# A graph layer and an expert layer in one kernel: who adds bias times degree, and who makes the first norm's statistics

**Profile.** How to read it: one execution, slowest core, us unless ns; L and a number is a source line. 1 busy time by engine, 2 the same in 40 slices (tenths; PEclk the granted TensorE clock), 3 DMA queues, 4 the chain that set the end, 5 groups by cost and what they waited for, 6 DMA issues and landing times.

```text
span 421.8 us, 11713 instructions
## 1 busy us (share of the span) xinstructions
PE 404.5 (96%) x3381; PEld 395.5 (94%) x3381; DVE 327.0 (78%) x870; ACT 252.3 (60%) x604; POOL 290.7 (69%) x316
## 2 busy tenths in 40 slices
PE   8999999999999999988999999999999999999990
PEld 5899999999999999978899999999999999999990
DVE  5979888888888888877857778689677877786660
ACT  5854444444445555346477787667677776776660
POOL 5465888888888888867446766666666656666562
PEclk9999999999999999999999999999999999999997
DMA  7625774444444441137446554453253523221110
GB/s 262 228 102 200 251 251 151 152 152 151 152 152 152 150 152 53 51 103 241 134 119 203 151 181 138 110 194 95 88 192 100 173 69 121 85 88 37 48 53 3
DMA packets 40486, 57.86 MB, mean 137 GB/s; under 512 B 4734, under 2 KB 29182, under 8 KB 40448
## 3 DMA queue, kind: packets, MB, share of 16 engines
q1 hardware_dynamic: 29536, 35.22, 26.7%
q0 software_dynamic: 6624, 16.92, 11.2%
q10 hardware_dynamic: 4288, 5.25, 3.8%
HBM read 38.07 MB, written 20.62 MB: 139 GB/s over the span
## 4 chain that ended last, share of the span: by engine, by line
PE 39%; POOL 24%; issue 17%; DMA 10%; DVE 4%; POOLq 2%; SPq 2%; ACT 1%; DVEq 0%; ACTq 0%
PE ao_ps L610 15%; POOL expert_rows L1224 10%; POOL x L1216 8%; PE pj_ps L599 7%; DMA rt<-expert_rows 7%; PE pi_ps L599 7%; POOL rs L1197 3%; PE pi_ps L504 2%; PE zt_ps L589 2%; PE pj_ps L504 2%; DMA out<-y,tok 2%; PE ao_ps L525 2%; PE zt_ps L432 1%; DMA expert_rows<-filling 1%; POOL out L1175 1%
## 5 line engine op out<-in xcount | busy, mean ns | idle before, releaser
L1175 POOL DMA_INDIRECT out<-y,tok x72 | 75.5, 1049 | 68.0 <-DVE y L997 55.8
L1224 POOL DMA_INDIRECT expert_rows<-x,slot_i x64 | 68.7, 1074 | 18.4 <-issue 16.6
L980 DVE TENSOR_TENSOR hl_<-hr,hh 128x256 fp32r<-128x256 f32 x144 | 60.5, 426 | 18.3 <-ACT hh L768 12.1
L674 ACT ACTIVATE mj_h<-pj_ps,rs 128x264 fp32r<-128x264 f32 x64 | 30.8, 482 | 66.0 <-PE pj_ps L504 63.5
L765 ACT ACTIVATE hr<-pj_ps,b_t 128x256 f32<-128x256 f32 x72 | 34.2, 475 | 56.2 <-PE pj_ps L599 56.1
L525 PE MATMUL ao_ps<-mj_h,adj_h 128*128 128x264 f32 x256 | 64.9, 284 | 0.0
L525 PE MATMUL ao_ps<-mj_l,adj_h 128*128 128x264 f32 x256 | 64.9, 284 | 0.0
L1281 POOL TENSOR_TENSOR res<-rt,b_sb 128x512 f32<-128x512 f32 x33 | 42.8, 1298 | 13.4 <-DVE hl_ L980 8.8
L1216 POOL TENSOR_TENSOR x<-xin,mi 128x528 f32<-128x528 f32 x32 | 43.0, 1344 | 9.3 <-ACT xin L685 9.0
L525 PEld LDWEIGHTS ao_ps<-mj_h,adj_h 128*128 128x128 f32 x256 | 48.3, 189 | 0.0
L525 PEld LDWEIGHTS ao_ps<-mj_l,adj_h 128*128 128x128 f32 x256 | 48.2, 188 | 0.0
(11 more groups left out here) (186 smaller groups left out, 1344.6 us busy)
## 6 DMA issues: line engine op xcount, KB each, us to landing
rt<-expert_rows SPq DMA_DIRECT2D x38, 260.0 KB
xt<-x_t SPq DMA_DIRECT2D x16, 512.0 KB, 5.5
xin<-x SPq DMA_DIRECT2D x16, 512.0 KB, 4.0
stage<-L_ffn_W ACTq DMA_DIRECT2D x10, 512.0 KB, 4.3
stage<-L_ffn_W SPq DMA_DIRECT2D x6, 512.0 KB, 5.6
expert_rows<-filling SPq DMA_DIRECT2D x9, 260.0 KB, 2.6
out<-y,tok POOLq DMA_INDIRECT x72
stage<-adj_t SPq DMA_DIRECT2D x2, 512.0 KB, 7.0
```

Source lines behind the costliest of these rows:

```text
L674: act.activation(mj_h[b % 2][:, t, :], pj_ps[t % 2][:, 0:GX], ACT.Identity, scale=rs1[b % 2][:, t:t + 1]).then_inc(s_mjh, 1)
L980: dve.tensor_tensor(hl_[:, c, :], hr[:, c, :], hh[:, c, :].bitcast(F32), ALU.subtract).then_inc(s_hl, 1)
L1175: pool.indirect_dma_start(out=out_rows, out_offset=bass.IndirectOffsetOnAxis(ap=tokens.bitcast(U32), axis=0), in_=values, in_offset=None, ...
L1224: pool.indirect_dma_start(out=rows, out_offset=bass.IndirectOffsetOnAxis(ap=slot_i[b % 2][:, t:t + 1].bitcast(U32), axis=0), in_=x1[b % X1 ...
```

**Timings so far.**

| what | before |
| --- | --- |
| time, median of 3 runs | 424.25 us (423.19 to 428.97) |
| the profiled execution's own time | 423.59 us |
| its span in the trace | 421.8 us |
| granted TensorE clock, mean | 0.993 |
| PE busy | 404.5 us (96%) |
| DVE busy | 327.0 us (78%) |
| POOL busy | 290.7 us (69%) |
| ACT busy | 252.3 us (60%) |

**Reference program.**

```python
def _layernorm(x, axis=-1, eps=1e-05):
    m = jnp.mean(x, axis=axis, keepdims=True)
    v = jnp.var(x, axis=axis, keepdims=True)
    return (x - m) / jnp.sqrt(v + eps)

# x: (16, 512, 256) float32, adj: (512, 512) int32 of 0 and 1
# graph layer, W: (256, 512), b: (256,)
Wi, Wj = (W[:, :Din], W[:, Din:])
mi = jnp.einsum('bkd,od->bko', x, Wi)
mj = jnp.einsum('bkd,od->bko', x, Wj)
a = adj.astype(x.dtype)
deg = a.sum(axis=1)
out = deg[None, :, None] * (mi + b) + jnp.einsum('ij,bjo->bio', a, mj)

x = x + _L0_gnn_ref(_layernorm(x, axis=-1), adj, L0_gnn_W, L0_gnn_b)
x = x + _L0_ffn_ref(_layernorm(x, axis=-1), ...)   # each token through one of 8 experts
```

**Change tried.** The degree rows, the bias rows and their matmul are gone. A tile deg_b holds the product of bias and degree for each of the four token tiles, made once by VectorE, and VectorE evicts the i products in one instruction, scaled and with deg_b added; the i products' PSUM bank now waits for that eviction as well. From the third batch on, ScalarE sums each tile of x (accumulating output), makes the negative means, then sums the squares of x less its mean, and writes the variance. The product of degree and inverse deviation goes from GpSimd to VectorE, and the low part of the next x comes later in VectorE's list.

```diff
 # TensorE
             def proj_i(b, t):
...
                 if n >= 2:
                     pe.wait_ge(s_xg, n - 1)
+                    pe.wait_ge(s_mi, n - 1)
...
             def agg(b, i, parts):
...
                 if n == 0:
-                    pe.wait_ge(s_degl, 1)
-                    pe.wait_ge(s_gbr, 4)
                     pe.wait_ge(s_deg, 1)
...
-                pe.matmul(bank, deg_w[:, tokens], gb_rows[:], start=True, stop=False)
 # ScalarE
-            def evict_i(b, t):
+            def gate_columns(b, t):
                 act.wait_ge(s_pi, NT * b + t + 1)
-                if t == 0:
-                    act.wait_ge(s_ds1, b + 1)
-                    if b >= 2:
-                        act.wait_ge(s_q, 2 * (b - 1))
-                act.activation(mi[b % 2][:, t, :], pi_ps[t % 2][:, 0:GX], ACT.Identity,
-                               scale=ds1[b % 2][:, t:t + 1]).then_inc(s_mi, 1)
                 act.activation(xin[b % XINS][:, t, 0:E], pi_ps[t % 2][:, GX:GX + E], ACT.Copy).then_inc(s_xg, 1)
+            def sums1(b, t):
+                if t == 0:
+                    act.wait_ge(s_x[b % XINS], loads(b, XINS))
...
+                act.activation(unread[:, t, :], xin[b % XINS][:, t, E:], ACT.Copy, accum_out=sum1[:, t:t + 1]).then_inc(s_sum1, 1)
+            def means1(b):
...
+                act.activation(mean1[:], sum1[:], ACT.Copy, scale=-1.0 / D).then_inc(s_mean1, 1)
+            def squares(b, t):
...
+                act.activation(unread[:, t, :], xin[b % XINS][:, t, E:], ACT.Square, bias=mean1[:, t:t + 1],
+                               accum_out=squares1[:, t:t + 1]).then_inc(s_sq1, 1)
+            def variance1(b):
...
+                act.activation(ve1[:], squares1[:], ACT.Identity, scale=1.0 / D, bias=eps[:, 0:1]).then_inc(s_ve1, 1)
...
             for s in range(1, B):
-                for t in range(NT):
-                    evict_j(s, t)
-                    evict_i(s, t)
-                    if t == 0 and s + 1 < B:
-                        high_x(s + 1)
-                    if t == 1:
-                        number_tokens(s)
+                evict_j(s, 0)
+                gate_columns(s, 0)
+                if s + 1 < B:
+                    high_x(s + 1)
+                evict_j(s, 1)
+                gate_columns(s, 1)
+                number_tokens(s)
+                if s + 1 < B:
+                    for t in range(HALF):
+                        squares(s + 1, t)
+                evict_j(s, 2)
+                gate_columns(s, 2)
+                if s + 1 < B:
+                    for t in range(HALF, NT):
+                        squares(s + 1, t)
+                    variance1(s + 1)
+                evict_j(s, 3)
+                gate_columns(s, 3)
+                if s + 2 < B:
+                    for t in range(NT):
+                        sums1(s + 2, t)
+                    means1(s + 2)
 # VectorE
+            def evict_i(b, t):
+                dve.wait_ge(s_xg, NT * b + t + 1)
...
+                dve.scalar_tensor_tensor(mi[b % 2][:, t, :], pi_ps[t % 2][:, 0:GX], ds1[b % 2][:, t:t + 1],
+                                         deg_b[:, t, :], ALU.mult, ALU.add).then_inc(s_mi, 1)
+            def scale_degrees(b):
...
+                dve.tensor_tensor(ds1[b % 2][:], rs1[b % 2][:], deg[:], ALU.mult).then_inc(s_ds1, 1)
...
+            for t in range(NT):
+                dve.tensor_scalar(deg_b[:, t, :], gb[:], deg[:, t:t + 1], None, ALU.mult).then_inc(s_degb, 1)
+            evict_i(0, 0)
+            evict_i(0, 1)
...
             for s in range(1, B):
                 low_mj(s, 0)
-                if s < B - 1:
-                    statistics1(s + 1)
-                else:
+                scale_degrees(s)
+                evict_i(s, 0)
+                if s == B - 1:
...
                 low_mj(s, 1)
-                if s < B - 1:
-                    low_x(s + 1)
-                else:
+                evict_i(s, 1)
+                add_x1(s - 1, 1)
+                statistics2(s - 1, 0)
+                if s == B - 1:
...
                 low_mj(s, 2)
+                evict_i(s, 2)
...
                     find_slots(s - 2)
+                if s < B - 1:
+                    low_x(s + 1)
                 add_x1(s - 1, 2)
                 low_mj(s, 3)
+                evict_i(s, 3)
                 add_x1(s - 1, 3)
 # GpSimd
             def add_mi(b, h):
...
                 pool.wait_ge(s_xg, NT * b + HALF * (h + 1))
+                pool.wait_ge(s_mi, NT * b + HALF * (h + 1))
...
-            scale1(1)
+            power1(1)
```

More of the change, by code:

```diff
@@ L100, in moe_gnn_kernel @@
         deg_row = sb("deg_row", [32, S])
-        deg_w = sb("deg_w", [P, S], F32R)
         deg = sb("deg", [P, NT])
@@ L111, in moe_gnn_kernel @@
         gb_w = sb("gb_w", [P, KD, P])
-        gb_h = sb("gb_h", [P, GX], F32R)
-        gb_rows = sb("gb_rows", [P, GX], F32R)
+        deg_b = sb("deg_b", [P, NT, GX])
+        eps = sb("eps", [P, 1])
+        sum1 = sb("sum1", [P, NT])
+        mean1 = sb("mean1", [P, NT])
+        squares1 = sb("squares1", [P, NT])
+        unread = gw_n[:].rearrange("p k n -> p (k n)").rearrange("p (t n) -> p t n", t=NT)
         wg_sb = sb("wg_sb", [P, KD, E])
@@ L213, in moe_gnn_kernel @@
         s_gb = sem("gnn_bias_with_gate_columns")
-        s_gbh = sem("gnn_bias_high")
-        s_gbr = sem("gnn_bias_rows")
         s_dps = sem("degrees_in_psum")
-        s_degw = sem("degrees_high")
         s_degr = sem("degree_row")
-        s_degl = sem("degrees_low")
+        s_degb = sem("bias_times_degrees")
         s_dct = sem("degrees_transposed")
@@ L229, in moe_gnn_kernel @@
         s_bn1, s_ve1 = sem("bn1"), sem("var_and_eps1")
+        s_sum1, s_mean1, s_sq1 = sem("sums1"), sem("means1"), sem("square_sums1")
+        SUMMED = 2
         s_rs1, s_ds1 = sem("inverse_std1"), sem("degree_times_inverse_std1")
@@ L524, in agg @@
                         for mj in (mj_h, mj_l):
-                            m = pe.matmul(bank, (adj_h, adj_l)[a][:, j, tokens], mj[b % 2][:, j, :], start=False,
+                            m = pe.matmul(bank, (adj_h, adj_l)[a][:, j, tokens], mj[b % 2][:, j, :],
+                                          start=(j == 0 and a == parts[0] and mj is mj_h),
                                           stop=(j == NT - 1 and a == parts[-1] and mj is mj_l))
@@ L563, in steps @@
                 pe.wait_ge(s_xg, NT * B)
+                pe.wait_ge(s_mi, NT * B)
                 pe.wait_ge(s_mjl, NT * B)
@@ L675, in evict_j @@
                                scale=rs1[b % 2][:, t:t + 1]).then_inc(s_mjh, 1)
-            def evict_i(b, t):
+            def gate_columns(b, t):
                 act.wait_ge(s_pi, NT * b + t + 1)
+                act.activation(xin[b % XINS][:, t, 0:E], pi_ps[t % 2][:, GX:GX + E], ACT.Copy).then_inc(s_xg, 1)
+            def sums1(b, t):
                 if t == 0:
-                    act.wait_ge(s_ds1, b + 1)
-                    if b >= 2:
-                        act.wait_ge(s_q, 2 * (b - 1))
-                act.activation(mi[b % 2][:, t, :], pi_ps[t % 2][:, 0:GX], ACT.Identity,
-                               scale=ds1[b % 2][:, t:t + 1]).then_inc(s_mi, 1)
-                act.activation(xin[b % XINS][:, t, 0:E], pi_ps[t % 2][:, GX:GX + E], ACT.Copy).then_inc(s_xg, 1)
+                    act.wait_ge(s_x[b % XINS], loads(b, XINS))
+                    if b > SUMMED:
+                        act.wait_ge(s_mean1, b - SUMMED)
+                        act.wait_ge(s_sq1, NT * (b - SUMMED))
+                act.activation(unread[:, t, :], xin[b % XINS][:, t, E:], ACT.Copy, accum_out=sum1[:, t:t + 1]).then_inc(s_sum1, 1)
+            def means1(b):
+                act.wait_ge(s_sum1, NT * (b - SUMMED + 1))
+                if b > SUMMED:
+                    act.wait_ge(s_sq1, NT * (b - SUMMED))
+                act.activation(mean1[:], sum1[:], ACT.Copy, scale=-1.0 / D).then_inc(s_mean1, 1)
+            def squares(b, t):
+                if t == 0:
+                    act.wait_ge(s_mean1, b - SUMMED + 1)
+                    act.wait_ge(s_ve1, b)
+                act.activation(unread[:, t, :], xin[b % XINS][:, t, E:], ACT.Square, bias=mean1[:, t:t + 1],
+                               accum_out=squares1[:, t:t + 1]).then_inc(s_sq1, 1)
+            def variance1(b):
+                act.wait_ge(s_sq1, NT * (b - SUMMED + 1))
+                act.wait_ge(s_rs1, b)
+                act.activation(ve1[:], squares1[:], ACT.Identity, scale=1.0 / D, bias=eps[:, 0:1]).then_inc(s_ve1, 1)
             def split_quarter(e, i, k, tiles_done):
@@ L709, in _ @@
             act.activation(gw_h[:, 0:KD, GX:], wg_c[:], ACT.Copy).then_inc(s_gwh, 1)
+            act.wait_ge(s_zero, 2)
             for j in range(NT):
@@ L723, in _ @@
             evict_j(0, 2)
-            evict_i(0, 0)
-            evict_i(0, 1)
+            for t in range(HALF):
+                gate_columns(0, t)
             evict_j(0, 3)
```

(72 more changed lines are left out.)

**Estimate beforehand.** It took PE's matmuls to bound stage one, with DVE and POOL also near 10.2 us per batch. Winning 4.8 us over some 15 batches and losing 1.5 at the start was summed as about 3.5 us less: 420.8 us, 415.5 to 426.5.

**After the run.** Change in run time: +3.7%.

| what | before | after |
| --- | --- | --- |
| time, median of 4 runs each | 425.23 us (423.19 to 428.97) | 440.85 us (437.22 to 441.45) |
| ratio, 95% interval | | 1.0366 (1.0317 to 1.0415) |
| the profiled execution's own time | 423.59 us | 440.63 us |
| its span | 421.8 us | 438.7 us |
| PE busy | 404.5 us | 404.2 us |

What follows compares the result with a forecast made beforehand.

Steps and rivals of the forecast that it cites:

- 4.8 us won and 1.5 lost: Whole kernel: 0.32 us less per batch over some 15 batches, 4.8 us; at the start an estimated 1.5 us back.
- Removal of the bias matmul: Stage one, PE: one matmul of 21 fewer per tile, 0.12 us each, 0.49 us per batch, at most 7.7 us.
- VectorE's sum: Stage one batches: VectorE gains four evictions and a product, loses two statistics and a step; 9.2 to 9.8 us, within 10.2.
- TensorE's floor: Stage one batches: without the bias matmuls, TensorE's matmuls alone would take 10.2 us per batch.
- The way to the other side: Stage one: low part of x, late behind third eviction, makes PE wait every batch; 10.9 us, kernel 429; over 2% slower 0.09.
- The start: Start of stage one: PE's third i product waits for four bias and degree products and an eviction, 1.5 us back.
- The end of stage one: Last batch to stage two's first layer: the prediction gave no separate term for it.

**Why the prediction was wrong.**

The prediction was 420.8 us, in a range up to 426.5, with a 9% chance of slower by over 2%; the kernel took 440.85, against 425.23 before. Its terms, 4.8 us won and 1.5 lost, make a gain of 3.3 us, where it said about 3.5; this slip is small. Its steps, one by one:

**The main cause.** VectorE makes the low part of the next x from two operands in SBUF. The change moved this instruction to a place in VectorE's list that falls beside GpSimd's add of x and mi. There the two engines shut each other out: the low part takes 2312 ns instead of 1208, GpSimd's power behind the add 2067 instead of 1048. VectorE waited for other engines 7.9 us in 80 us before the change and not at all after it, so it has nothing to absorb 1.1 us more per batch, and a batch takes 11.23 us instead of the 10.27 that it takes without the collision. Putting this one instruction back to its earlier place brought the changed kernel from 440.85 to 427.89 us, 13.0 of the 15.6 us that the change had cost; in the traces 11.1 us of it lie in thirteen batches. Moving it alone in the old kernel gave the same 2311 ns and made that kernel 1.35% slower (0.46 to 2.24%). Leaving it late, but as an instruction of the same size with one of its two operands in PSUM (multiplied by zero, so that the low part is left out of the products), gave 1215 ns and 429.55 us.

The Trainium skill bears this out on its page "SBUF — State Buffer", section "Who interferes with whom": a VectorE instruction with two SBUF inputs contends with a GpSimd instruction that reads SBUF, the second to start being fully blocked, while one with at most one SBUF input outside the two-port modes is not. The traces agree for the add: the low part with two SBUF inputs, begun 0.13 us behind it, ended 1.10 us after it, 2.33 us in all, while the add kept its 1.36 us; with one SBUF input it took 1215 ns. They do not agree in one place: in the first of the thirteen batches a low part begun 0.3 us into GpSimd's power of 4 elements per partition took 1.22 us and was not blocked. There the measurement decides.

**Removal of the bias matmul: right, but hidden in the changed kernel.** The forecast was 0.12 us per matmul, a floor of 10.2 us per batch, and about 10.35 with some waits. With the low part back in its earlier place, a batch took 10.27 us against 10.74 before, 6.15 us over thirteen batches; TensorE was busy 20.00 of 20 us.

**VectorE's sum: the step that failed.** The prediction added up lengths: four evictions at 485 ns and a small product in, two statistics out, net 0.55 us, from 9.2 to 9.8 us per batch. The evictions were priced right, at 485 ns. But the sum took every other instruction at the length it had in its old place. The low part's 1.1 us more, and 0.2 us more for a small variance step that now ended with GpSimd's other add, were left out. Together they are more than twice the net that was summed. With the low part back VectorE was busy 18.68 of 20 us, which is 9.6 us per batch and near the sum; in the changed kernel it was 19.00 of 20, which is 10.7 and more than TensorE's floor.

**The way to the other side: right in place, wrong in mechanism, size and chance.** It named the low part as late because of its place in VectorE's list, with TensorE waiting in every batch, at 10.9 us per batch and 429 us, which is still within 2% of the time before. TensorE did wait for it, 12 times in the batches and once at the start, 8.6 us in all. But its lateness came from the stall and not from its place: in the same place with one operand in PSUM, without the stall, there was no such wait.

**The start: mis-sized.** The forecast was 1.5 us lost for the products of bias and degree and the first eviction; TensorE's wait for that eviction was 1.5 us. The whole stretch to batch 2 lost 3.4 us, and 2.4 with the low part back. In the changed kernel TensorE also waited there 1.1 us for a low part of x, 0.8 us for the low part of the graph weights and 0.5 us for that of the adjacency, none of them among its waits in the kernel before.

**The end of stage one: put at nothing.** From the last batch to the first layer of stage two the kernel lost 3.5 us (16.80 to 20.33), and 3.3 with the low part back (20.09). VectorE's list of that batch gained four evictions, 1.9 us, and two quarters of the expert's weights, which VectorE splits beside GpSimd's add there, took 2.53 us instead of 1.28. TensorE stood still for 3.0 us before the last aggregations, waiting for the last low part of mj; the longest wait of this stretch before the change was 1.4 us. Then its granted clock fell to 0.50, the 1.2 GHz level, and its matmuls started 0.22 us apart instead of 0.12. Over the stretch the clock was 1.00 before, 0.92 after, which makes an estimated 1.6 us of the 20.33, and 0.83 with the low part back. Putting the weight quarters back to their earlier place as well moved the wait from mj_l (3.0 to 1.7 us) to the chosen experts (2.2 us) and left the time as it was, 427.19 against 427.89 us. What brought the clock down, and how the loss divides between it and the waits, was not isolated.

So even without the collision the gain in the batches is eaten: 6.15 us won, 2.4 and 3.3 lost at the two ends, and the kernel with the low part back took 1.0041 times the time before (0.9997 to 1.0086). The rest of the span, which the diff does not touch, took 234.3 us before, 239.3 after and 236.5 with the low part back in single traces, while the times of the kernel with the low part back spread from 423.79 to 432.01 us. It took 238.5 us where the late low part had one operand in PSUM, so without the collision, and 234.0 in the old kernel with the low part late, so with it. Whether that part has a cause in the change stays open.

**What to carry to other kernels.**

Moving an instruction in an engine's list changes what it runs beside: for VectorE and GpSimd, look up which of their instructions read two operands from SBUF, and lay each such VectorE instruction beside GpSimd's scatters rather than its adds: here the low part took 1.21 us beside a scatter and 2.31 beside an add. When a profile shows an instruction of known size at twice its length and a neighbour of the other engine long too, read them as a stall, not as work; busy time counts it. And when an engine is to be filled to the brim, price its list with its lengths in the new places, and the first and last rounds apart from the steady ones: a wait of TensorE in the last round was followed here by a stretch at half its clock.

**What the runs showed of the hardware.**

Even a power over 4 elements per partition on GpSimd went from 1.05 to 2.06 us when the low part, begun before it, held it up; begun before the low part, it took 1.02 us and the low part 1.22. A VectorE step over 4 elements, which reads one operand from SBUF and not two, went from 0.17 to 0.37 us beside GpSimd's add, ending with it, and to 0.65 in the old kernel with the low part late, again beside an add; so two SBUF operands are not the only sign to look for. The larger instructions that read PSUM and one SBUF operand, or make statistics from one, were not lengthened: in the changed kernel the statistics that started at 112.08 us took 0.71 us beside GpSimd's add that began at 111.84 (0.715 on average before), and the evictions took 485 ns on average. An indirect scatter issued by GpSimd can be held up as well: in the kernel before, one that started at 112.10, while the low part ran from 111.41 to 112.62, took 1.38 us where its neighbours took 0.97.

TensorE's granted clock fell to 0.50 in the changed kernel from 192.5 to 195.5 us, behind a wait of 3.0 us. In the kernel before, a wait of 1.4 us left it at 1.00; in that kernel with the low part moved late, one of 1.3 us was followed by 0.50 from 194 to 196 us. So the length of the wait alone does not tell whether it falls.
